# Residual quantizer: one index search over up to four tiles, and indices spread by DMA instead of by TensorE

**Trace summary.** The page is one execution under the profiler, slowest core; times in us unless marked ns, Lnnn a source line. Parts: engine busy times, 40 slices in busy tenths (PEclk is TensorE's granted clock), DMA queues, the critical chain, the costliest instruction groups (busy, mean ns, idle before and its releaser), DMA issues. The chain is left out here.

```text
span 1554.9 us, 34103 instructions
## 1 busy us (share of the span) xinstructions
PE 1363.4 (88%) x11811; PEld 584.3 (38%) x11830; DVE 1247.5 (80%) x5010; ACT 979.4 (63%) x1655; POOL 1045.2 (67%) x772
## 2 busy tenths in 40 slices
PE   5899999999999999999997899995888847777775
PEld 1333333333333333333332566663656611121111
DVE  6999999999999999999998545565222258887886
ACT  2688888888888888888884434431000035766754
POOL 5789999999999999999992133232000029998886
PEclk9999999999999999999999999997999979896977
DMA  8000000000000000000000455321000011202001
GB/s 183 9 1 9 4 9 4 2 9 5 9 4 2 9 4 2 12 2 1 2 2 1 97 122 118 82 46 55 1 2 2 1 49 43 46 1 52 10 14 27
DMA packets 23915, 41.13 MB, mean 26 GB/s; under 512 B 8416, under 2 KB 13792, under 8 KB 23744
## 3 DMA queue, kind: packets, MB, share of 16 engines
q1 hardware_dynamic: 21248, 36.46, 9.9%
q10 hardware_dynamic: 2496, 2.50, 0.7%
HBM read 9.20 MB, written 2.10 MB: 7 GB/s over the span
## 5 line engine op out<-in xcount | busy, mean ns | idle before, releaser
L454 POOL TENSOR_SCALAR l_onehot<-l_ib,c_iota 128x512 bf16<-128x512 f16 x250 | 390.9, 1564 | 47.0 <-ACT l_ib L396 47.0
L567 DVE FIND_INDEX8 l_idx<-l_top,l_scored 128x8 uint32<-128x256 f32 x1024 | 412.9, 419 | 0.0
L247 PE MATMUL ps<-l_ct_slot,l_res 32*128 32x512 f32 x2048 | 406.3, 605 | 0.0
L584 DVE CUSTOM_DVE_ANT_0 l_scored<-ps,l_gain 128x256 f32<-128x256 f32 x1024 | 377.5, 415 | 6.2 <-ACT l_gain L378 5.3
L378 ACT ACTIVATE l_gain<-ps 128x768 f32<-128x768 f32 (+1 forms) x384 | 284.1, 740 | 103.4 <-PE ps L247 99.9
L1812 POOL TENSOR_TENSOR l_isum<-l_term 128x512 f32<-128x512 f32 x160 | 204.9, 1311 | 36.5 <-DVE l_term L1916 21.4
L270 PE MATMUL ps<-l_onehot,l_cbp_slot 128*32 128x512 bf16 x3072 | 213.7, 385 | 4.0 <-ACT l_signed L402 2.6
L241 PE MATMUL ps<-l_csq,l_row_slot 32*128 32x512 bf16 x1024 | 154.2, 393 | 14.6 <-DVE l_top L584 7.4
L1542 PE MATMUL ps<-l_isum,w_l_w_dsc 64*64 64x512 f32 x640 | 106.6, 733 | 61.0 <-POOL l_isum L1812 60.0
L247 PEld LDWEIGHTS ps<-l_ct_slot,l_res 32*128 32x128 f32 x2048 | 155.1, 192 | 10.4 <-issue 0.8
L1732 ACT ACTIVATE ps<-ps,w_l_minus 128x512 f32<-128x512 f32 x192 | 118.5, 662 | 51.2 <-DVE l_term L1922 35.8
(11 more groups left out here) (199 smaller groups left out, 1954.4 us busy)
## 6 DMA issues: line engine op xcount, KB each, us to landing
l_xi<-l_xt SPq DMA_DIRECT2D x120, 128.0 KB
l_xi<-l_xz SPq DMA_DIRECT2D x36, 144.2 KB, 3.1
X<-in_x SPq DMA_DIRECT2D x16, 128.0 KB, 9.1
out<-X SPq DMA_DIRECT2D x16, 128.0 KB, 2.2
l_xr<-l_xt SPq DMA_DIRECT2D x30, 64.0 KB
l_ct<-in_codes_t SPq DMA_DIRECT2D x4, 448.0 KB, 14.7
l_ct_slot<-l_ct SPq DMA_DIRECT2D x7, 256.0 KB, 2.3
l_cbp_slot<-l_cbp SPq DMA_DIRECT2D x8, 96.0 KB, 1.9
```

Of the source, the lines that this page charges most:

```text
L247: pe.matmul(ps[:, at + n - FIRST[k], :], res[rows, i, P * tt:P * (tt + 1)], ct_slot[rows, par, :], start=False, stop=True, skip_group_chec ...
L454: nc.gpsimd.tensor_scalar(onehot[:, i % 2, g, 0, :], ib16[:, i % 2, g, :], iota[:, 0:1], None, ALU.is_equal).then_inc(s_near, 1)
L567: nc.vector.max_index(idx8[:, i % 2, n, :], top[:, i % 2, n:n + 1].to_broadcast([P, 8]), scored[:, WIDE * (k % 3) + n - FIRST[k], :]).then ...
L584: nc.vector.tensor_tensor_reduce(out=scored[:, WIDE * (k % 3) + m, :], in0=ps[:, WIDE * (k % 2) + m, :PAIRED], in1=gain[:, WIDE * (k % 2) ...
```

**Old kernel.**

- median of 3 runs: 1557.75 us (1553.85 to 1558.92)
- span of the profiled execution, first to last instruction: 1554.9 us
- busy in that span: PE 88%, DVE 80%, POOL 67%, ACT 63%
- the quantizer's periods: from about 20 us to 827 us of the span

**Computes.**

```python
def stage(res, cb):
    d = jnp.sum(res * res, axis=1, keepdims=True) - 2.0 * jnp.einsum('ne,ke->nk', res, cb) + jnp.sum(cb * cb, axis=1)
    idx = jnp.argmin(d, axis=1)
    q = cb[idx]
    return (res - q, q)
_, qs = jax.lax.scan(stage, x, codebooks)
quant = jnp.sum(qs, axis=0)
```

**Modification.** What it does, all of it in the first block:

- The tiles of a unit go in five slots, (4, 3, 4, 3, 2) in even periods and (3, 4, 3, 4, 2) in odd ones, alternating between areas of four and three PSUM banks; the bank of the spread is gone. The tiles of a slot lie in different partition groups (tile n is in group n // 4 now).
- One `max_index` looks for the maxima of a whole slot in up to 4 x 256 values. So that a maximum is found only in its own tile, tile m of a slot is multiplied by 4096 to the power m in its T. The scores are made positive and bounded for that by a shift that the setup computes. The found position modulo 256 is the index: a VectorE `bitwise_and` masks 32 indices of 16 bits, and a VectorE transpose turns them in blocks of 32x32.
- SP writes the turned indices (8 KB) to DRAM and, when that has landed, reads them back spread over 128 partitions (4 KB each, 512 KB). The 16 spread matmuls, the cast on ACT and the four copies out of PSUM are gone.
- All four near halves are made by POOL in one place, two periods behind; all far halves by ACT in two pairs of 1024 elements. Both read 16-bit integers in pieces of 32 elements.
- The setup has one DMA for all small constants, a mean of the codes taken off, the bound, and the work of `keep` and of the codes' differences moved from POOL's setup to its first eight periods.

The core of the diff:

```diff
-GROUPS = (3, 3, 3, 3, 2, 2)
+AREAS = ((0, 4), (4, 3))
+PICK = 7
+STEP_UP = 4096.0
+PLANS = (
+    ((0, (0, 4, 8, 12)), (1, (1, 5, 9)), (0, (2, 6, 10, 14)), (1, (7, 11, 15)), (0, (3, 13))),
+    ((1, (4, 8, 12)), (0, (1, 5, 9, 13)), (1, (2, 6, 10)), (0, (3, 7, 11, 15)), (1, (0, 14))),
+)
+SLOTS = 5
...
 SP
+            for v in range(ALL):
+                par, stage = v % 2, v // UNITS + 1
+                sp.wait_ge(s_turned, START + v + 1)
+                if v >= 2:
+                    sp.wait_ge(s_ib[par], ib_ready(v - 2))
+                sp.dma_start(scratch[par].rearrange("b s c -> (b s) c"), turned[:, par, :]).then_inc(s_wrote[par], 16)
+                sp.wait_ge(s_wrote[par], START + 16 * (v // 2 + 1))
+                if v >= 2:
+                    sp.wait_ge(s_near, START + G * (v - 1))
+                    sp.wait_ge(s_far, far_ready(v - 2))
+                sp.dma_start(ib[:, par],
+                             scratch[par, :, 0:TILES, :].rearrange("b s c -> b (s c)").partition_broadcast(P)
+                             ).then_inc(s_ib[par], 16)
...
 ACT
-                    if k == 1 and early:
-                        nc.scalar.copy(idx16[:, vi % 2, :], idx8[:, vi % 2, :, 0]).then_inc(s_idx, 1)
-                    if k >= 2 and early:
-                        nc.scalar.copy(ib16[:, vi % 2, k - 2, :], ps[:, SPREAD, :]).then_inc(s_ib, 1)
+            ORDER = ((("away", 0),), (), (("far", 0),), (("away", 2),), (("far", 2),))
+                    if k == 0 and fresh is not None:
+                        act.wait_ge(s_ib[fresh % 2], ib_ready(fresh))
+                        if fresh >= 2:
+                            act.wait_ge(s_middle, START + fresh - 1)
...
 POOL
+                if fresh is not None:
+                    pool.wait_ge(s_ib[fresh % 2], ib_ready(fresh))
+                    if fresh >= 2:
+                        pool.wait_ge(s_middle, START + fresh - 1)
+                    near(fresh, 0)
...
+                    for g in range(1, G):
+                        near(fresh, g)
...
 DVE
-                for n in range(FIRST[k], END[k]):
-                    nc.vector.max_index(idx8[:, i % 2, n, :], top[:, i % 2, n:n + 1].to_broadcast([P, 8]),
-                                        scored[:, WIDE * (k % 3) + n - FIRST[k], :]).then_inc(s_found, 1)
+                base, by = tiles[0], tiles[1] - tiles[0]
+                nc.vector.max_index(idx[:, w % 2, base:base + 7 * by + 1:by],
+                                    top[:, w % 2, k, :],
+                                    scored[:, at, 0:len(tiles) * PAIRED]).then_inc(s_found, 1)
+            def turn(v):
+                dve.wait_ge(s_found, START + SLOTS * (v + 1))
+                if v >= 2:
+                    dve.wait_ge(s_wrote[v % 2], START + 16 * (v // 2))
+                nc.vector.tensor_scalar(masked[:, v % 2, :], idx[:, v % 2, 0:2 * TILES], PAIRED - 1, None,
+                                        ALU.bitwise_and).then_inc(s_masked, 1)
+                dve.wait_ge(s_masked, START + v + 1)
+                nc.vector.transpose(turned[:, v % 2, :], masked[:, v % 2, :]).then_inc(s_turned, 1)
+                            in0=ps[:, at + m, :PAIRED], in1=gain[:, at + m, :], scale=STEP_UP ** m, scalar=LOWEST,
+                    if k == 0 and early is not None:
+                        find(early, SLOTS - 1)
+                    if k == 1 and early is not None:
+                        turn(early)
+                    if k == 2 and mid is not None:
+                        add_middle(mid)
+                    if k:
+                        find(w, k - 1)
```

More of the change, by code:

```diff
@@ L155, in block_l0, with back, low, spread @@
         s_border = sem("next_border")
[L157 to L173, removed]
+        def back(w, n):
+            return w - n if 0 <= w - n < ALL else None
+        def low(par, g, n):
+            return ib[:, par].rearrange("p b (s c) -> p s b c", c=C)[:, TT * g:TT * (g + n)]
+        def spread(tile):
+            return tile.rearrange("p (s b c) -> p s b c", b=TT, c=C)
+        def ib_ready(v):
+            return START + 16 * (v // 2 + 1)
+        def far_ready(v):
+            return START + min(v + 1, POOL_UNITS) * 2 + max(v + 1 - POOL_UNITS, 0)
         block = ctx.enter_context(nc.Block())
@@ L224, in _, with scores @@
             mm.then_inc(s_csqp, 1)
[L225 to L232, removed]
+            pe.wait_ge(s_sums, START + 2)
+            for a in range(2):
+                pe.matmul(ps[:, 1, 0:2], csq_w[:, a, :], sums[:, :, a], start=(a == 0), stop=(a == 1))
+            for a in range(2):
+                mm = pe.matmul(ps[:, 2, 0:1], one[:].to_broadcast([P, P]), sums[:, 1, a:a + 1], start=(a == 0),
+                               stop=(a == 1))
+            mm.then_inc(s_all, 1)
+            pe.wait_ge(s_csq, START + 6)
+            pe.wait_ge(s_row, START + 1)
+            pe.wait_ge(s_diff0, START + 2)
+            pe.wait_ge(s_roots, START + 2)
+            ready = START + 16 * len(CONSTS)
+            def scores(w, k):
+                area, tiles = PLANS[w % 2][k]
+                at, i, par = AREAS[area][0], w % UNITS, w // UNITS % 2
                 if k == 0:
@@ L462, in period @@
+            for w in range(ALL):
+                fresh, mid, done = back(w, 2), back(w, 3), back(w, 5)
+                if done is not None:
+                    pool.wait_ge(s_sign, START + done + 1)
                     pool.sem_inc(s_alone, 1)
-                    nc.gpsimd.tensor_tensor(signed[:], signed[:], step[:, vi % KEPT, :],
+                    nc.gpsimd.tensor_tensor(signed[:], signed[:], step[:, done % KEPT, :],
                                             ALU.mult).then_inc(s_signed, 1)
-                if fresh:
-                    near(fresh[0], fresh[1], 2)
@@ L488, in period @@
                     pool.sem_inc(s_alone, 1)
-                    nc.gpsimd.tensor_tensor(product[:, vi % 2, :], res[:, vi, :], step[:, vi % KEPT, :],
+                    nc.gpsimd.tensor_tensor(product[:, mid % 2, :], res[:, mid % UNITS, :], step[:, mid % KEPT, :],
                                             ALU.mult).then_inc(s_product, 1)
-                if early:
-                    near(early[0], early[1], 1)
-            periods(period, 0)
+                for i in KEEPS.get(w, ()):
+                    keep(i)
@@ L667, in drain @@
                     next_image()
-                if done:
-                    leave(done[1])
-            periods(drain, DRAIN)
+                leave(done % UNITS)
             dve.wait_ge(s_out, START + UNITS)
```

554 lines of the change are left out of this document (285 added, 269 removed).

**Forecast.** TensorE and DVE were both taken as full at 12.47 us a period. DVE's period falls to 11.5, 62 periods save 60 us, setup adds 1, so span 1496 and time 1499 us; range 1482 to 1545, own range 1486 to 1512.

**Outcome.** The edit saved 2.8% of the run time.

The kernel before took 1558.34 us (median of four runs), the changed one 1513.68 (1508.97 to 1518.52), a ratio of 0.972 [0.969 to 0.974]. The forecast was 1499 with a range of 1482 to 1545: the direction and the range hold, and the gain was 45 us where 59 were promised. The profiled execution has a span of 1511.6 us, 43.3 less than before, where the sum had 59 less.

What follows compares the result with a forecast made beforehand.

Steps and rivals of the forecast that it cites:

- Two limits at once: Even periods: TensorE and DVE both fill the 12.47 us period, so a gain must relieve both.
- A slot of four at 1.18 us: TensorE: four tiles cost 1.18 us like two or three, upper bound 1.57; new TensorE period 10.1 us, up to 10.9.
- 0.13 us for each find saved: DVE: 0.13 us is paid per find instruction; sixteen finds become five, 1.43 us less a period.
- Mask and transpose at 0.35 us: DVE: the two new instructions add 0.35 us a period in full, bounds 0.2 to 0.85.
- Hand-over at 0.11 us a period: DVE waiting in the longer loop T, scores, gain, T: 0.11 us a period, bounds 0 to 0.4.
- ACT and POOL: Neither bounds the period: ACT falls from 11.1 to about 8.7 us, POOL from 11.6 to 10.1.
- Rival B: POOL becomes the bound if its one-hot from 16-bit pieces costs more; at 2.0 us the time is 1517; chance 0.08.
- The trip: Indices written to DRAM and read back: 6.1 us, bounds 4.7 to 8, hidden with 1.3 us to spare.
- limit of 7.4 us: Longest index round trip through DRAM still hidden, counted back from the T's of slot 1 in an odd period.
- rival A: Late index round trip makes ACT's wait the pace, period trip plus 4.1 us; chance 0.12 slower, 0.10 milder form.
- Setup at +1 us: Before the first scores: the new chain runs beside the old one, +1 us, bounds -1 and +4.
- Drain at 0 us: After the last T: DVE's 3.35 us wait covers the added work and spreads vanish; 0 us, bounds -2 and +3.

Runs made afterwards that it cites:

- before_merged: Kernel before with one find per slot instead of one per tile, indices of all but a slot's first tile left out: 1545.46 us, period 12.37.
- after_split: Changed kernel with one find for each tile again, sixteen a period: 1595.35 us, period 12.96.
- trip_1: Changed kernel with one extra 8 KB DMA write, waited for, ahead of the real index write: 1512.87 us, period 11.64.
- trip_3: Changed kernel with three extra 8 KB DMA writes, each waited for, ahead of the real index write: 1642.84 us, mean period 13.86.
- best: Changed kernel without the mask, with TensorE fillers in the drain, and ACT's deviation ahead of the root in the setup: 1483.79 us, 0.952 of before.
- warm: Changed kernel with 34 filler matmuls of 512 columns on TensorE in the waits of the drain: 1504.6 us, 0.965 of before.
- near_small: Changed kernel with POOL's one-hot covering 128 of its 512 columns, the others staying zero: 1504.7 us, period 11.50.
- no_mask: Changed kernel without the mask; ACT and POOL read the low byte of each 16-bit index instead: 1495.4 us, 0.960 of before.

**Why the prediction was right, and where its sizes were off.**

1. **Two limits at once.** Right, and the step on which the forecast rests. before_merged shows TensorE's own limit at 12.37 us (12.5 in the prediction), after_split shows that TensorE's relief is worth nothing without the finds.
2. **A slot of four at 1.18 us.** Right; the bound of 1.57 was not needed.
3. **0.13 us for each find saved.** Right: 0.12 by after_split, and by the starts on DVE's timeline the finds fell from 6.43 to 5.00 us a period, the 1.43 of the sum. It was read off two instructions of other kinds and held for this one.
4. **Mask and transpose at 0.35 us.** Mis-sized: 0.57 and 0.34 us in turn, 0.455 on average, within the bounds of 0.2 to 0.85. The short DVE row was right about the instruction alone (0.17) and told nothing of POOL beside it, which the prediction left out of the sum without a reason. This is 0.1 of the gap between 11.5 and 11.63 us.
5. **Hand-over at 0.11 us a period.** Right: the T's wait for gains 5.3 us in 52 periods, 0.10 each.
6. **ACT and POOL.** Right that neither bounds. POOL has the 10.1 us a period of the sum (86.74% of 11.63), ACT 9.4 (81.19%) instead of 8.7, at no cost. Rival B (a dearer one-hot) falls: 1565 ns.
7. **The trip.** Taken as 6.1 us, it was 5.4 on average, because the write of 8 KB took 1.4 us and not the 2.2 of a 128 KB write. The limit of 7.4 us and the price past it (trip + 4.1) fit trip_1 and trip_3, so rival A was a correct mechanism that the trip was too short for. The Trainium skill (DMA: Bandwidth & Descriptors, Anatomy of one DMA) has 2.0 us as the fixed part of a DMA that GpSimd issues; these are issued by SyncE, and the whole write took less. Its formula gives 3.2 for the read, an estimate, and the read took 3.7. Its Specifications have pieces under 512 B pay a read-modify-write; if these 64 B pieces paid one, it fitted into the 1.4 us.
8. **Setup at +1 us.** Mis-sized: +2.6 in the profiled execution, within the bounds of -1 to +4. The new chain mean, root, bound, scaled rows does not run beside the old one but ends later: the first scores start at 18.67 us instead of 16.46, released by the scaled rows, and a table load of ACT lies on the way (taking it off in the run best moved the first scores to 18.31 only):

```profile
14.96 1.28 ACT L387 ACT_TABLE_LOAD   x1 [6.30 <-PE ps L272]
...
18.70 0.61 PE L293 MATMUL ps<-l_csq,l_row_slot 32*128 32x512 bf16 x4 [3.83 <-ACT l_row_slot L391]
```

9. **Drain at 0 us.** Wrong, and outside its bounds of -2 to +3: +6.9 in the profiled execution, some 4.5 on average. The step that failed is "the spreads vanish from it": they were counted as work that goes, and no price was put on TensorE running at the lower clock for longer. The earlier trace rows showed DVE waiting 3.35 us for picks, and the windows of the drain before, at 0.60 and 0.83, had the warning in them and were not read. warm settles that the clock is the cause of the length. Why the clock falls for longer than before stays open: trip_1 and trip_3 have no spreads and were at 0.89 like the kernel before, which has them, and a run of the changed kernel with spreads put back was not made.

In spans: 1496 forecast, 1511.6 seen. The stretch of T's is 5.4 us longer than forecast (806.1 - 60 = 746.1 against 751.5; 62 periods at 0.13 would be 8, and the first two, for which nothing was forecast, came out 3.3 shorter), the setup 1.6, the drain 6.9, and the scatter of the later blocks 1.8, together 15.7. The misses all went one way, and 1513.68 lies just above the forecast's own range (1486 to 1512). It is inside 1482 to 1545 by the room that was left for rival A, which did not come about; that much is luck.

**What to carry to other kernels.**

When two engines are full at once, price each one's relief separately, for the gain is the smaller of the two. Bound a new DMA round trip by counting back from its reader, and then the slack is known before the trip's own time is. In a thin stretch such as a drain, read the granted clock in short windows first: the engine that has the least to do there may be the one that sets its length, and, as in warm, work given to it can make the stretch shorter.

**What had not been expected of the hardware.**

The mask, a DVE operation on 128x32 16-bit numbers, takes 0.17 us alone, and up to 0.63 when it meets a 1.55 us one-hot of POOL. What it costs depends on where it begins: in the first 0.46 us of the one-hot it is held until 0.71 to 0.74 us into it (51 of 52 masks), from 0.55 to 0.93 it is not held, and from 0.99 on it is held to the end. With POOL's operation cut to 605 ns, hardly a mask meets one and the mean is 174 ns. Why there is a free stretch in the middle is open. No run placed the mask there on purpose. The finds don't show it: their means did not move in near_small.

ACT and POOL read every second byte of a 16-bit tile at no extra price in no_mask (1141 and 1565 ns), so a mask whose only purpose is to keep the low byte can be left away. And TensorE, left waiting 5.20 us, took 2.75 us for a group of 24 matmuls that takes 1.48 at the full clock, for most of 18 us on end; in trip_1, after a wait of 5.21 us in the same place, it was back at the full clock one group later.
